# A fused cross attention and mixture-of-experts kernel: another order of the router's work in attention, and w2 in high and low parts from other blocks

### What does this kernel compute?

```python
def attention(teacher_logits, teacher_features, Wq, bq, Wk, bk):
    query = einsum('bnc,dc->bnd', teacher_features, Wq) + bq
    key = einsum('bnc,dc->bnd', teacher_features, Wk) + bk
    energy = einsum('bnd,bmd->bnm', query, key)
    return einsum('bln,bmn->blm', teacher_logits, softmax(energy, axis=-1))

def ffn(hidden_states, Wg, W1, W2, W3, bias):      # 8 experts, top 2, F = 256
    x = hidden_states.reshape(-1, 512)
    routing_weights = sigmoid(x @ Wg.T)
    _, top_k_index = top_k(routing_weights + bias, 2)
    w = take_along_axis(routing_weights, top_k_index, axis=1)
    w = w / w.sum(axis=1, keepdims=True)
    expert_w = einsum('tk,tke->te', w, one_hot(top_k_index, 8))
    h1, h3 = einsum('th,efh->tef', x, W1), einsum('th,efh->tef', x, W3)
    return einsum('tef,ehf->th', silu(h1) * h3 * expert_w[:, :, None], W2)

x = x + tanh(g_xattn) * attention(layernorm(x), ctx, Wq, bq, Wk, bk)
x = x + tanh(g_ffn) * ffn(layernorm(x), Wg, W1, W2, W3, bias)
```

### Which lines change?

The order of instructions inside `step` and `last_step` changes on every engine: the router's products for batch b-1 (`logits`), until now in one run behind the energies, are put one by one between projections, energies, the table and the first product of attention, and in `last_step` between the products of attention; on VectorE the one-hot tiles of a batch are made in the next step, and `norm2(b - 1, 1)` comes ahead of `select(0)`. To allow that, some PSUM banks are given out anew (the router's logits have other banks). Of w2, the high parts of the first half now lie in one tile, and the second half is split as well, from block 17, its high parts in two tiles. For the space, routing tiles share a tile with the high parts of w2, and the scratch of the software DMA queue is 2048 in place of 4096. The low parts of a half of w2 are made one before and one behind the turned g of block 13 (and 17).

Tiles, banks, VectorE, ScalarE and GpSimd:

```diff
 SPLIT_FROM = (4, 6, 7, 11)
 WARMING = 9
-W2_SPLIT_FROM = PEELED - 1
-assert KN == NB == 4 and T == 4 and KF == 2 and COLS == P and BLOCKS % GATHERS == 3 and (BLOCKS - 1 - PEELED) % GATHERS == 0
+W2_FROM = (13, 17)
+assert KN == NB == 4 and T == 4 and KF == 2 and COLS == P and BLOCKS % GATHERS == 3
 
...
         gate = sb("gate", [P, 2])
 
         ident = sb("ident", [P, P])
-        iota_f = sb("iota_f", [P, P])
         neg_half = sb("neg_half", [P, T])
-        lower = sb("lower", [P, E, E])
-        before = sb("before", [P, P], F32R)
-        ones = sb("ones", [P, P], F32R)
+        def parts(tensor, *sizes):
+
+            ends = [sum(sizes[:i + 1]) for i in range(len(sizes))]
+            return [tensor[:, end - size:end] for size, end in zip(sizes, ends)]
+
+        w2_hi1b = sb("w2_hi1b", [P, E * N // 2])
+        routing = iter(range(0, 768, 32))
+
+        def route(*shape):
+
+            words = 1
+            for n in shape:
+                words *= n
+            first = [next(routing) for _ in range(words // 32)][0]
+            view = w2_hi1b[:, first:first + words]
+            names = "abc"[:len(shape)]
+            return view if len(shape) == 1 else view.rearrange(f"p ({' '.join(names)}) -> p {' '.join(names)}",
+                                                               **dict(zip(names, shape)))
+
+        lower, iota_f, wg_sb = route(E, E), route(P), route(KN, E)
+        g_hi, g_lo = sb("g_hi", [P, 2 * P], F32R), sb("g_lo", [P, 2 * P], F32R)
+        ones, before = g_hi[:, 0:P], g_hi[:, P:2 * P]
         token_id = sb("token_id", [P, NB * T])
...
-        turned = sb("turned", [P, 4 * KN * P])
+        w2_hi0 = sb("w2_hi0", [P, E * N])
+        turned, xn_even = parts(w2_hi0, E * N // 2, E * N // 2)
+        hots = sb("hots", [P, E * N // 2], F32R)
+        xn_bufs = [v.rearrange("p (t n) -> p t n", t=T) for v in (xn_even, rows_sb[:, T * N:])]
         xnT, xgT = (v.rearrange("p (u k m) -> p u k m", u=2, k=KN) for v in parts(turned, 2 * KN * P, 2 * KN * P))
-        _, wqk_sb, zero_rows = parts(turned, 2 * KN * P, KC * 2 * D, N)
+        _, wqk_sb, zero_rows = parts(w2_hi1b, E * N // 2 - (KC * 2 * D + N), KC * 2 * D, N)
...
-        ez = sb("ez", [P, T, E])
-        ez1 = sb("ez1", [P, T, E])
...
-        gT_hi, gT_lo = ones[:], before[:]
-
-        w2_hi = [hots[:], turned[:].bitcast(F32R)]
-        w2_lo = w2_raw[0][:].bitcast(F32R)
+        gT_hi, gT_lo = g_hi[:, 0:P], g_lo[:, 0:P]
+
+        w2_hi = [[(slice(0, N), w2_hi0[:].bitcast(F32R))],
+                 [(slice(0, N // 2), hots[:]), (slice(N // 2, N), w2_hi1b[:].bitcast(F32R))]]
+        w2_lo = [w[:].bitcast(F32R) for w in w2_raw]
 
 
...
         ps_r = bank("ps_r", [P, 512])
-        ps_qk = [[ps_a[1], ps_a[0]] if b == 1 else [ps_e[2], ps_e[0]] for b in range(NB)]
+        ps_qk = [[ps_a[1], ps_e[0]] if b == 1 else [ps_e[2], ps_e[0]] for b in range(NB)]
         ps_energy = [ps_e[2], ps_e[0], ps_e[1], ps_e[2]]
-        ps_av = [ps_a[1], ps_a[0], ps_e[0], ps_e[1]]
+        ps_av = [ps_a[1], ps_e[0], ps_a[0], ps_e[1]]
         ps_av_last = [ps_a[1], ps_e[0], ps_e[1], ps_a[0]]
         ps_pT = [[ps_t[0][:], ps_t[1][:]] + [i[:].rearrange("p (t m) -> p t m", t=T) for i in two]
-                 for two in [(ps_e[0], ps_e[1])] + [(ps_a[0], ps_e[2])] * (NB - 1)]
+                 for two in [(ps_a[0], ps_e[1])] + [(ps_e[0], ps_e[2])] * (NB - 1)]
         ps_gt = ps_e[2][:, 0:F].rearrange("p (k m) -> p k m", k=KF)
-        ps_logit = ps_r[:, 0:T * E].rearrange("p (t e) -> p t e", e=E)
...
-        def w2_half(h):
-
-            whole = w2_raw[0][:].rearrange("p (e n) -> p e n", e=E)[:, :, h * N // 2:(h + 1) * N // 2]
-            return whole, w2_hi[h].rearrange("p (e n) -> p e n", e=E)
+        def w2_half(k, h):
+
+            if len(w2_hi[k]) == 1:
+                columns = slice(h * (E * N // 2), (h + 1) * (E * N // 2))
+                return w2_raw[k][:, columns], w2_hi[k][0][1][:, columns]
+            columns, high = w2_hi[k][h]
+            return w2_raw[k][:].rearrange("p (e n) -> p e n", e=E)[:, :, columns], high.rearrange("p (e n) -> p e n", e=E)
 
         block = ctx.enter_context(nc.Block())
...
 
                 top(b + 1, 0)
+                top(b + 1, 1)
                 if b > 1:
-                    route_weights(b - 2)
-                top(b + 1, 1)
+                    row_hots()
+                    col_hots(b - 2)
                 inverse(b + 1, 0)
                 top(b + 1, 2)
-                if b > 1:
-                    add_table(b - 2)
                 inverse(b + 1, 1)
                 norm1(b, 0)
                 inverse(b + 1, 2)
                 top(b + 1, 3)
+                if b > 1:
+                    route_weights(b - 2)
+                    add_table(b - 2)
                 norm1(b, 1)
                 inverse(b + 1, 3)
                 if b == NB - 2:
                     norm1(b + 1, 0)
+                residual(b, 0)
                 compare(b - 1)
                 choose(b - 1)
-                residual(b, 0)
                 residual(b, 1)
                 norm2(b, 0)
...
                 residual(b, 3)
-                row_hots()
-                col_hots(b - 1)
                 if b < NB - 2:
                     norm2(b, 1)
+                else:
+                    row_hots()
+                    col_hots(b - 1)
 
             def last_step(b):
                 route_weights(b - 2)
...
+                norm2(b - 1, 1)
+                select(0)
                 residual(b, 0, True)
-                select(0)
-                norm2(b - 1, 1)
                 take_blocks(0)
                 residual(b, 1, True)
...
                 dve.wait_ge(gt_done, j + 1)
-                if isinstance(j, int) and j < W2_SPLIT_FROM:
+                if j < W2_FROM[0]:
                     nc.vector.tensor_copy(glT, ps_gt).then_inc(glT_ready, 1)
-                else:
+                elif j < W2_FROM[1]:
                     nc.vector.tensor_copy(gT_hi, ps_gt[:, 0, :]).then_inc(gT_hi_ready, 1)
                     nc.vector.tensor_copy(glT[:, 1, :], ps_gt[:, 1, :])
-                    dve.wait_ge(gT_hi_ready, j - W2_SPLIT_FROM + 1)
+                    dve.wait_ge(gT_hi_ready, j - W2_FROM[0] + 1)
                     nc.vector.tensor_tensor(gT_lo, ps_gt[:, 0, :], gT_hi,
                                             ALU.subtract).then_inc(glT_ready, 1)
-
-            def w2_low(h):
-
-                dve.wait_ge(w2_raw_read, 1)
-                dve.wait_ge(w2_hi_ready, h + 1)
-                whole, high = w2_half(h)
-                nc.vector.tensor_tensor(whole.bitcast(F32R), whole, high, ALU.subtract)
+                else:
+                    both = ps_gt.rearrange("p k m -> p (k m)")
+                    nc.vector.tensor_copy(g_hi[:], both).then_inc(gT_hi_ready, 1)
+                    dve.wait_ge(gT_hi_ready, j - W2_FROM[0] + 1)
+                    nc.vector.tensor_tensor(g_lo[:], both, g_hi[:], ALU.subtract).then_inc(glT_ready, 1)
+
+            def w2_low(k, h):
+
+                dve.wait_ge(w2_raw_read, k + 1)
+                dve.wait_ge(w2_hi_ready, 2 * k + h + 1)
+                whole, high = w2_half(k, h)
+                nc.vector.tensor_tensor(whole.bitcast(F32R), whole, high, ALU.subtract).then_inc(w2_lo_ready, 1)
...
-                if s == PEELED:
-                    for h in range(2):
-                        w2_low(h)
                 e = expert_of(s)
+                halved = [k for k in range(KF) if s == W2_FROM[k] + 1]
+                for k in halved:
+                    w2_low(k, 0)
                 if s > 0:
                     turn_g(s - 1)
+                for k in halved:
+                    w2_low(k, 1)
                 under_hidden(s)
                 split = [k for k in range(KN) if s == SPLIT_FROM[k] - 1]
...
-            def w2_high(h):
+            def w2_high(k, h):
 
                 act.wait_ge(table_done, NB)
                 act.wait_ge(w2_loaded, 16 * 4)
-                whole, high = w2_half(h)
+                if k == 0:
+                    for i in range(2):
+                        act.wait_ge(xn_stored[NB - 2][i], 16)
+                else:
+                    act.wait_ge(slots_ready, len(PARTS))
+                    act.wait_ge(last_weights_stored, 16 * 2)
+                whole, high = w2_half(k, h)
                 nc.scalar.copy(high, whole).then_inc(w2_hi_ready, 1)
 
...
-                exponentials(b + 1, 0)
                 normalise(b - 1, 2)
                 normalise(b - 1, 3)
+                exponentials(b + 1, 0)
+                evacuate_xnT(b - 1, 2, 0)
                 exponentials(b + 1, 1)
+                evacuate_xnT(b - 1, 3, 1)
                 exponentials(b + 1, 2)
-                evacuate_xnT(b - 1, 2, 0)
-                evacuate_xnT(b - 1, 3, 1)
                 exponentials(b + 1, 3)
+                shift_rows(b, 0)
                 router_exp(b - 1)
-                shift_rows(b, 0)
                 shift_rows(b, 1)
```

(171 more changed lines are left out.)

### What does the profiler show before the change?

How to read it: one execution, slowest core, us unless ns; L and a number is a source line. 1 busy time by engine, 2 the same in 40 slices (tenths; PEclk the granted TensorE clock), 3 DMA queues, 4 the chain that set the end, 5 groups by cost and what they waited for, 6 DMA issues and landing times.

```text
span 343.7 us, 5435 instructions
## 1 busy us (share of the span) xinstructions
PE 327.5 (95%) x1579; PEld 239.6 (70%) x1579; DVE 192.4 (56%) x475; ACT 148.2 (43%) x262; POOL 167.6 (49%) x176
## 2 busy tenths in 40 slices
PE   8999999998999899999999998999999999999992
PEld 5458668757887845576767676787778778778761
DVE  2496468985998428847986738334334433432430
ACT  2648474535544344747635642223332322323320
POOL 2735714713494602551865763644553664454323
PEclk9999998996799879999999999999999999999999
DMA  7969799196913491663157376455656655654544
GB/s 198 390 228 433 248 334 416 52 302 212 416 72 105 103 326 62 151 105 59 36 117 127 63 131 118 75 112 89 124 100 122 100 96 115 114 95 103 92 62 61
DMA packets 22300, 53.82 MB, mean 157 GB/s; under 512 B 3872, under 2 KB 3904, under 8 KB 21248
## 3 DMA queue, kind: packets, MB, share of 16 engines
q0 software_dynamic: 8800, 20.64, 33.4%
q1 hardware_dynamic: 13472, 32.83, 26.6%
HBM read 33.74 MB, written 19.73 MB: 156 GB/s over the span
## 4 chain that ended last, share of the span: by engine, by line
PE 78%; DVE 12%; issue 3%; ACT 2%; DMA 2%; POOL 1%; POOLq 1%; DVEq 0%; SPq 0%; ACTq 0%
PE ps_e L1431 33%; PE ps_a L1458 7%; PE ps_a L1453 6%; PE ps_t L1326 5%; PE ps_a L1316 4%; PE ps_a L1461 4%; PE ps_r L1266 3%; PE ps_e L1316 3%; PE ps_e L1441 3%; PE ps_e L1244 3%; PE ps_e L1233 2%; PE ps_a L1463 2%; DVE split_ops L485 1%; DVE st L522 1%; DMA plain_ops<-ctx_cols 1%
## 5 line engine op out<-in xcount | busy, mean ns | idle before, releaser
L1174 POOL DMA_INDIRECT out<-plain_ops,slot_tok x39 | 65.7, 1685 | 78.6 <-ACT plain_ops L1019 38.5
L753 DVE SCALAR_TENSOR_TENSOR plain_ops<-plain_ops,probs_xg,ps_e 128x256 f32<-128x256 f32 x39 | 18.7, 480 | 85.0 <-ACT plain_ops L1013 83.2
L1158 POOL DMA_INDIRECT probs_xg<-xn_dram,slot_tok x39 | 45.3, 1161 | 21.1 <-issue 13.1
L1013 ACT ACTIVATE plain_ops<-ps_e 128x256 f32<-128x256 f32 x39 | 15.0, 384 | 81.9 <-PE ps_e L1431 81.9
L1019 ACT COPY plain_ops<-ps_a 128x512 f32<-128x512 f32 x39 | 22.9, 587 | 42.4 <-PE ps_a L1463 28.4
L1431 PE MATMUL ps_e<-split_ops 128*128 x136 | 38.6, 344 | 0.0
L1431 PE MATMUL ps_e<-w,split_ops 128*128 x128 | 35.7, 397 | 0.0
L1458 PE MATMUL ps_a<-w,plain_ops 128*128 x52 | 26.8, 596 | 2.1 <-DVE before L765 2.1
L1431 PEld LDWEIGHTS ps_e<-split_ops 128*128 128x128 f32 x136 | 25.6, 188 | 4.6 <-issue 1.9
L1431 PEld LDWEIGHTS ps_e<-w,split_ops 128*128 128x128 f32 x128 | 24.1, 188 | 5.7
L1431 PE MATMUL ps_e<-w,turned 128*128 x56 | 28.0, 633 | 0.0
(11 more groups left out here) (204 smaller groups left out, 661.7 us busy)
## 6 DMA issues: line engine op xcount, KB each, us to landing
w<-w SPq DMA_DIRECT2D x4, 2048.0 KB, 12.2
xT_sb<-x_cols SPq DMA_DIRECT2D x4, 1024.0 KB, 6.5
w<-w SPq DMA_DIRECT2D x4, 1024.0 KB, 7.9
w<-x_rows SPq DMA_DIRECT2D x4, 512.0 KB, 8.1
rows_sb<-x_rows SPq DMA_DIRECT2D x4, 512.0 KB, 8.8
out<-w SPq DMA_DIRECT2D x4, 512.0 KB, 5.4
xn_dram<-xn_even SPq DMA_DIRECT2D x4, 512.0 KB, 4.4
out<-rows_sb SPq DMA_DIRECT2D x4, 512.0 KB, 6.8
```

The lines of the kernel that those rows point to most:

```text
L1158: nc.gpsimd.indirect_dma_start(xg[:, buf, :], None, xn_dram[0:rows, :], bass.IndirectOffsetOnAxis(ap=slot_tok[:, j:j + 1], axis=0)).then_i ...
L1174: nc.gpsimd.indirect_dma_start(out[0:rows, :], bass.IndirectOffsetOnAxis(ap=slot_tok[:, j:j + 1], axis=0), y_sb[:, par, :], None, compute_ ...
```

### What were the times without the change?

| what | value |
|---|---|
| time, median of 3 runs (us) | 343.66 (343.52 to 346.31) |
| the profiled execution's own time, its span (us) | 345.52, 343.7 |
| mean granted TensorE clock | 0.968 |
| PE busy (us, share) | 327.5 (95%) |
| PEld busy | 239.6 (70%) |
| DVE busy | 192.4 (56%) |
| ACT busy | 148.2 (43%) |
| POOL busy | 167.6 (49%) |
| DVE busy of 4 us, in the four stretches from 92 to 108 us | 3.79, 3.93, 3.90, 3.37 |
| granted clock in the stretches 52 to 56, 116 to 120, 120 to 124 us | 0.57, 0.64, 0.51 |
| from issue to landing, median, 200 to 340 us: scatter into out, gather from xn_dram (us) | 4.7, 4.2 |

### What did the forecast say?

The prediction took TensorE, busy for 95% of the span, to bound the kernel. From 343.7 us it took 5.6 for the expert slots and 5.5 for attention, giving 332.5 us, range 327.5 to 338.

### What happened to the run time?

The kernel now needs 1.9% more time.

The kernel became slower: 351.21 us (median of four runs, 350.28 to 351.86) against 344.11 us (343.52 to 346.31), a ratio of 1.0192 with a 95% interval of 1.014 to 1.0244. The forecast was 332.5 us. Timed once more, beside the last of the experiments, it took 350.16 against 346.59 us, ratio 1.0127 (1.01 to 1.0154). Two of the kernels of the experiments have two groups of times 7 to 8 us apart, with different mean granted clocks, so both groups are given there.

What follows compares the result with a forecast made beforehand.

Steps and rivals of the forecast that it cites:

- TensorE bounds the kernel, and its waits and half clock near 80 us come back: Attention: spreading the router's passes recovers most of some 4.9 us lost to the clock and much of 1 to 2 us of waits.
- the 5.5 us forecast here: Attention: the part of the recovered clock and waits expected to come through, some 5.5 us, as VectorE is almost full.
- VectorE is nearly full and sets when the lists are known: Attention, 92 to 104 us: VectorE almost full, setting when the lists of blocks are known; only some 5.5 us come through.
- The half clock at 116 to 124 us stays, perhaps moved: By the wait for the first gather: the half clock from 116 to 124 us stays, perhaps moved.
- The second half of w2 gives 0.15 us in each of 22 blocks: Expert slots, blocks 17 to 38: splitting the second half of w2 saves 22 x 0.15 = 3.3 us.
- The wait of 2.1 us for the low parts goes, the second half of w2 may give 0.3 back: Expert slots: low halves made before and behind the turned g should end TensorE's 2.1 us wait; second half may cost 0.3.
- 5.6 less had been forecast: Expert slots: all savings from w2's splitting and the low parts' wait, together about 5.6 us.
- High parts in one piece give 0.02 us a block: Expert slots, first half of w2: three passes at 0.69 us instead of 0.71, gaining 26 x 0.02 = 0.5 us.
- The smaller scratch may make each gather wait for the scatter before it: Software DMA queue, strongest way to slower: a pair takes 8.9 us against a 5 us slot, adding 137 us; slower 0.05.

### Why was the prediction wrong?

The measured outcome is +7.1 us in the medians (344.11 to 351.21) and +6.0 in the two profiled spans, where -11 was forecast. The main cause is the new order on ScalarE and VectorE in attention: the router's exponential stands behind `shift_rows`, and `compare` behind `residual(b, 0)`, so the routing waits for norm1, GpSimd's scales and the row shifts. VectorE waited 3.9 us for these shifts near 58 us and 2.4 near 92. Almost full from there on, it ends the one-hot tile on which the first list of blocks hangs at 111.5 us where it was 105.3, 6.2 us later. With the two orders put back and nothing else, both waits were gone, the tile came at 106.0 and the kernel took 345.3 us beside 346.2 for the kernel before. With only the one-hot tiles made in the same step again, the tile still came at 110.9; that kernel took 344.8 us in two runs, where in the profile the clock stayed full behind the tile, and 352.7 in two. So the late tile comes from the two orders, and what the clock does behind it decides about as much again, up to 8 us from run to run.

Point by point:

- "TensorE bounds the kernel, and its waits and half clock near 80 us come back." This is the step that failed, in sign. It had some ground: in the kernel before, the chain of work that ended last does run over TensorE at half clock, from 81.8 to 90.3 us, and on over VectorE:

```profile
81.75 3.58 PE ps_r L1266 x16
85.33 5.00 PE ps_a L1316 x12
90.33 1.42 DVE w L514 x2
```

But VectorE had nearly as much to do. With TensorE's new order kept and the two orders and the one-hot tiles put back, a profiled run had full clock all the way from 48 to 128 us; VectorE was busy for 19.1 of the 20 us from 85 to 105, and the tile came at 105.6 us, no sooner than before (105.3). So with this order the 5.5 us forecast here were not to be had near 80 us. In the changed kernel as it is, TensorE waited for VectorE and ScalarE: 3.5 us for the router's exponential, 1.9 and 2.8 for one-hot tiles. With products of the identity in these waits it waited 3.9 us for the second exponential instead, and the tile was no sooner. The prediction did say that VectorE is nearly full and sets when the lists are known, but took that for a cap on the gain; it did not ask what the diff puts ahead of the router on VectorE and ScalarE.

- "The half clock at 116 to 124 us stays, perhaps moved." It moved and grew: TensorE waited 2.8 us for the late tile, and the clock was 0.50 from 112 to 124 us, while the logits, the ranking and the listing ran. From the end of that tile to the turned g of block 0, where the steady run of blocks begins, the changed kernel took 23.0 us (21.7 when profiled once more), and 17.9 with the waits filled, which made the kernel 5.0 us faster (350.16 to 345.15). Before, that stretch was 21.3 us, with the half clock lying on the product of block 0 (5.57 us for it, 3.71 at full clock). So at full clock the last step is about 4 us shorter than before, some 2 of them from the clock on that product and the others from the order; at half clock it loses these 4 and 1.7 more. The sum for attention is 6.2 + 1.7 = 7.9 us longer, where 5.5 less had been forecast.

- "The second half of w2 gives 0.15 us in each of 22 blocks." The size for a block was right: a step from one block to the next fell from 5.014 to 4.848 us, 0.17 each. Only 19 of them show it whole, 3.2 us.

- "The wait of 2.1 us for the low parts goes, the second half of w2 may give 0.3 back." This term was mis-sized, and its row misread: the 2.1 us are two waits, and only the one at block 13 has to do with the low parts; the other is the last block's, which stayed (0.85 before, 1.05 after):

```profile
212.03 1.10 PE L1458 MATMUL ps_a<-w,plain_ops 128*128 x2 [1.27 <-DVE before L765]
...
335.29 1.10 PE L1458 MATMUL ps_a<-w,plain_ops 128*128 x2 [0.85 <-DVE before L765]
```

  VectorE needs 2 x 2.28 us to make the two low halves, and can't begin before TensorE has read the raw half; with one on each side of the turned g, TensorE still waited 0.4 us at the end of the product, and the step fell only from 6.56 to 6.02 us. The second half brought the same work again, and its step rose from 5.02 to 6.50 us. In sum the blocks are 2.35 us shorter and the end behind the last of them 0.5 us longer, where 5.6 less had been forecast; with attention as before and only w2 changed, the kernel took 344.88 beside 346.19 us (ratio 0.9966, 0.9929 to 1.0002).

- "High parts in one piece give 0.02 us a block." Nothing to be seen: 5.02 us before and 5.03 after in the three steps where this alone differs.

- "The smaller scratch may make each gather wait for the scatter before it." It does not: the steps of 4.85 us have no such wait, and TensorE waited for no gather there.

In the changed kernel the clock was 0.86 in the 4 us of the last step's wait and then 0.50, and it stayed at 1.00 when the wait was filled. The Trainium skill, page "TensorE: Matmul & The Clock Gate", section "Part 1: The HAM clock gate", says that the clock is halved when TensorE has been idle; these two traces agree, while a wait of 2.86 us in another kernel was followed by full clock. With both orders and the one-hot tiles put back, four runs of that one kernel took 339.4, 339.4, 346.5 and 346.3 us at mean clocks of 0.994, 0.992, 0.971 and 0.977. The same section says that the window in which activity is looked at runs freely, so that the point of a change varies from run to run. That this is why is not shown: no profile of the two longer runs was taken.

What stays open: how often the clock falls after a wait of that length, which of the two orders counts for more, and why the changed kernel lost 1.9% when first timed and 1.3% the second time.

### What carries over to other kernels?

When a diff reorders several engines, follow each moved instruction to what now stands ahead of it on its own in-order queue: here a 0.17 us exponential was put behind a chain over three engines. A wait or a half clock of the busiest engine is worth only what the chain that ends next lets through; look which engine has no idle time between there and the point where the next stage starts. For a one-time conversion in a steady loop, price the whole of it (here 4.6 us of VectorE) against one step of the loop, not only the wait that it now makes.

### What did the runs show of the hardware?

A wait of TensorE of 2.8 us was followed by 12 us at half clock in one kernel (0.50 from 112 to 124 us), while one of 2.86 us in another kernel's profiled run was followed by full clock. Dense products of the identity in place of the wait kept the clock at 1.00 there. A half clock of about that length, lying on the path, cost 3.8 us between two profiles on the same chip: from the last one-hot tile to the turned g of block 0 it was 21.7 us, and 17.9 with the wait filled, 0.9 us of these spent on filling past the tile. A kernel whose clock was full throughout attention had its last one-hot tile at 105.6 us, and the kernel before, in another order and with half clock from 80 to 88 us, at 105.3: the full clock alone did not bring the tile forward.
